# Moments of the layer norms taken in the stage ahead, and the last mixture of experts computed group by group

## What was changed

Layer norm: the last step of the stage ahead takes mean and variance of each batch with `bn_stats` and `bn_aggr` (`moments`), and the norm reads them; the first norm takes them itself, by groups. The table of the root is loaded at the end of the stage ahead.

```diff
+def moments(k, ch, dve, batches):
+    for n, b in enumerate(batches):
+        ch.go(dve.bn_stats(k.moment[:, n, :], k.x[:, b, :]))
+    ch.wait()
+    for n, b in enumerate(batches):
+        ch.go(dve.bn_aggr(k.mv[:, b, :], k.moment[:, n, :]))
+    ch.wait()
...
-            for h, s in enumerate(halves):
-                ch.done(dve.tensor_reduce(total[:, s], k.x[:, s, :], X, ALU.add))
...
+            for s in roots:
+                if not known:
+                    moments(k, ch, dve, range(s.start, s.stop))
+                dve.tensor_scalar(var[:, s], k.mv[:, s, 1], 1e-5, None, ALU.add).then_inc(var_ready, 1)
+            for g, s in enumerate(groups):
+                if g < len(roots):
+                    dve.wait_ge(std_ready, g + 1)
+                    ch.done(dve.reciprocal(inv[:, roots[g]], std[:, roots[g]]))
+                for b in range(s.start, s.stop):
+                    last = dve.tensor_scalar(rows_[:, b, :], k.x[:, b, :], k.mv[:, b, 0:1], inv[:, b:b + 1],
+                                             ALU.subtract, ALU.mult)
+                last.then_inc(xn_ready, 1)
```

```diff
-                    last = pe.matmul(ps[0:SQ, j, at:at + n], q1[:, j, :], ctxT[:, j, at:at + n],
+                    last = pe.matmul(ps[0:SQ, j, at:at + n], qT[:, b, :], ctxT[:, j, at:at + n],
...
-                pe.wait_ge(kept, b + 3)
...
+                    if t in (0, 4, 8, KT - 1):
+                        pe.wait_ge(kept, 4 * b + (9, 10, 11, 12)[(0, 4, 8, KT - 1).index(t)])
```

```diff
-            for half in range(2):
-                dve.wait_ge(k_high, half + 1)
-                low = kstack[64:128, 0, half * KHALF:(half + 1) * KHALF]
-                dve.tensor_tensor(low, kraw[64:128, half, :], low.bitcast(F32), ALU.subtract).then_inc(k_low, 1)
             dve.wait_ge(bound_full, 1)
...
             def batches(shifted):
-                block_queries(0)
-                if masked:
-                    mask_values(0)
...
+                        dve.wait_ge(added, b)
+                        moments(k, fin, dve, (b - 1,))
...
+            for half in range(2):
+                low_keys(0, half)
+                if half == 0:
+                    block_queries(0)
+            if masked:
+                mask_values(0)
             dve.wait_ge(numer_free, 1)
```

```diff
+            for e in range(E3):
+                up(e)
+                if e == COUNT:
+                    pe.wait_ge(ones_ready, 1)
...
+                if e == TURN:
+                    pe.wait_ge(weighted, 1)
+                    for g in range(TG):
+                        turn(g)
+            pick(0)
+            pick(1)
+            for n in range(STEPS):
+                g, e = divmod(n, E3)
+                if n + E3 < STEPS:
+                    up(n + E3)
+                if n + 2 < STEPS:
+                    pick(n + 2)
+                down(n)
+                if e == 1 and g:
+                    back(g - 1)
+                if e == E3 - 1:
+                    pe.matmul(py[:, g % 2, 0:NTG], b2[:, :], own[:, g * NTG:(g + 1) * NTG].bitcast(F32),
+                              start=False, stop=True).then_inc(y_full, 1)
+            back(TG - 1)
...
+            def down(n):
...
+                for ci in range(FC):
+                    pe.matmul(py[:, g % 2, 0:NTG], w2[:, e, ci, :], hidden[:, g % 2, e, ci, :],
+                              start=(e == 0 and ci == 0), stop=False)
...
+                dve.tensor_tensor(hidden[:, g % 2, e, :, :], hidden[:, g % 2, e, :, :],
+                                  pw[:, n % 2, 0:NTG].unsqueeze(1).to_broadcast([128, FC, NTG]), ALU.mult).then_inc(scaled, 1)
```

More of the change, by code:

```diff
@@ L162, in _, with layernorm @@
             ch.done(dve.tensor_scalar(k.negident[:, :], k.ident[0:H, 0:H], -1.0, None, ALU.mult))
-def layernorm(nc, k, tag, rows_to=None, loads=None, fills=None):
+def moments(k, ch, dve, batches):
[5 more added lines that the diff above has]
+    ch.wait()
+def layernorm(nc, k, tag, rows_to=None, loads=None, fills=None, known=True):
     with Scope(nc, tag) as c:
-        centred = c.sb("centred", [SQ, B, D])
-        square = c.sb("square", [SQ, B, D]) if rows_to is None else rows_to
-        total, mean, spread, var, std, inv = (c.sb(n, [SQ, B]) for n in "total mean spread var std inv".split())
+        rows_ = c.sb("rows", [SQ, B, D]) if rows_to is None else rows_to
+        var, std, inv = (c.sb(n, [SQ, B]) for n in "var std inv".split())
         turned = c.ps("turned", [128, TG, 512])
-        step, centred_ready, squared, var_ready, std_ready, xn_ready, turned_ready, copied = c.sems(
-            "step centred squared var std xn turned copied")
-        halves = [slice(h * B // 2, (h + 1) * B // 2) for h in range(2)]
+        step, var_ready, std_ready, xn_ready, turned_ready, copied = c.sems(
+            "step var std xn turned copied")
+        groups = [slice(g * BG, (g + 1) * BG) for g in range(TG)]
+        roots = [slice(0, B)] if known else groups
         block = c.block()
@@ L217, in _ @@
         def _(act):
[L218 to L223, removed]
+            if not known:
+                act.preload_act_table(ACT.Sqrt)
+            for n, s in enumerate(roots):
+                act.wait_ge(var_ready, n + 1)
                 act.activation(std[:, s], var[:, s], ACT.Sqrt).then_inc(std_ready, 1)
@@ L239, in loads @@
             sp.dma_start(bias[:, :], ins["L0_xattn_b"]).then_inc(w_in, 16)
-        layernorm(nc, k, "ln0", loads=loads)
+        layernorm(nc, k, "ln0", loads=loads, known=False)
         qT = c.sb("qT", [128, B, SQ])
-        q1 = c.sb("q1", [128, 2, SQ])
         ctxT = c.sb("ctxT", [128, 2, SK])
@@ L339, in outputs @@
                 last.then_inc(outed, 1)
+            pe.wait_ge(q_kept, TG)
             scores(0, 0, 0)
-            with pe.Fori(0, (B - 2) // 2) as i:
+            for i in range((B - 2) // 2):
                 scores(2 * i + 1, i, 1)
@@ L415, in adds @@
                                          ALU.mult, ALU.add).then_inc(added, 1)
+                dve.wait_ge(added, b + 3)
+                dve.bn_stats(k.moment[:, j, :], k.x[:, b, :]).then_inc(moment_step, 1)
+                dve.wait_ge(moment_step, 2 * b + 1)
+                dve.bn_aggr(k.mv[:, b, :], k.moment[:, j, :]).then_inc(moment_step, 1)
+                dve.wait_ge(moment_step, 2 * b + 2)
             inv_ready = c.sem("inv_ready")
+            moment_step = c.sem("moment_step")
             maxes(0, 0, 0)
-            with dve.Fori(0, (B - 2) // 2) as i:
+            for i in range((B - 2) // 2):
                 maxes(2 * i + 1, i, 1)
@@ L610, in place_free, with normals_dve @@
                 eng.wait_ge(self.peaked, 2 * old + kind // 2 + 1)
-    def keys_dve(self, dve, b, banks, between=(None, None)):
-        def normalize(ci):
+    def normals_dve(self, dve, b, banks):
+        for ci in range(3):
             a, m = KCHUNKS[ci]
@@ L765, in heads_attention, with _ @@
         KHALF = GROUPS // 2 * SK
+        @block.gpsimd
+        def _(pool):
+            for h in range(H):
+                g, p, j = h // GH, h % GH // 2, h % 2
+                at = 32 * g + (HD + 1) * j
+                pool.dma_start(wo2[at:at + HD, p, :], ins[f"wo{layer}"][h * HD:(h + 1) * HD, :]).then_inc(wo_in, 16)
         COLS = 16 * (3 + (2 if normed else 0))
@@ L1183, in _ @@
                 ch.done(dve.tensor_tensor(k.x[:, s, :], k.x[:, s, :], part[:, s, :], ALU.add))
+                moments(k, ch, dve, range(g * BG, (g + 1) * BG))
         @block.tensor
@@ L1273, in l2_ffn, with _ @@
         block = c.block()
+        @block.sync
+        def _(sp):
+            sp.wait_ge(cut, 3)
+            for part in range(2):
+                sp.dma_start(picker[part * E2:(part + 1) * E2, :, :].bitcast(F32), picked[:, :, :]).then_inc(picker_in, 16)
         @block.tensor
@@ L1457, in add @@
                                   ALU.add).then_inc(added, 1)
+                dve.wait_ge(added, g + 1)
+                moments(k, ch, dve, range(g * BG, (g + 1) * BG))
             dve.wait_ge(r_in, 32)
@@ L1976, in scale @@
                     ch.done(dve.tensor_tensor(k.x[:, s, :], k.x[:, s, :], rows_[:, s, :], ALU.add))
-            maker.keys_dve(dve, late[0], banks)
+                    moments(k, ch, dve, range(g * BG, (g + 1) * BG))
             def pick(g):
@@ L1983, in pick @@
                 dve.sem_inc(picked, 1)
+            maker.normals_dve(dve, late[0], banks)
             scale(0)
-            maker.keys_dve(dve, late[1], banks, (lambda: scale(1), lambda: scale(2)))
+            for n in (1, 2):
+                maker.largest_dve(dve, late[0], n)
+            maker.normals_dve(dve, late[1], banks)
+            scale(1)
+            scale(2)
             if more:
                 pick(0)
-                pick(1)
-            scale(3)
-            if more:
-                pick(2)
-                pick(3)
+                scale(3)
+                for g in range(1, TG):
+                    pick(g)
+            else:
```

(146 more changed lines are left out.)

343 lines of the change are left out of this document (90 added, 253 removed).

## The program it belongs to

```python
def _layernorm(x, axis=-1, eps=1e-05):
    m = jnp.mean(x, axis=axis, keepdims=True)
    v = jnp.var(x, axis=axis, keepdims=True)
    return (x - m) / jnp.sqrt(v + eps)
...
x = x + L0_xattn(_layernorm(x), ctx, mask)    # one head, a mask for each row
x = x + L0_ffn(_layernorm(x))                 # four rounds, 16 experts, the best one
x = x + L1_xattn(_layernorm(x), ctx)          # 16 heads
x = x + L1_ffn(_layernorm(x))                 # gated, with squared relu
x = x + L2_xattn(ctx, ctx, _layernorm(x), mask)
x = x + L2_ffn(_layernorm(x))                 # 64 experts, the best eight
x = x + L3_xattn(_layernorm(x), ctx)
x = x + L3_ffn(_layernorm(x))                 # 8 experts of 512 columns, gelu, the best two
...
# L3_ffn: h = gelu(x @ W1 + b1); y = h @ W2 + b2; out = y1 * w1 * keep1 + y2 * w2 * keep2
# keep: the row's position among those that chose the expert is below the capacity
```

## Baseline

| | before |
|---|---|
| median of 3 runs (lowest to highest) | 2509.19 us (2508.78 to 2511.66) |
| the profiled execution: its time, its span | 2497.96 us, 2496.2 us |
| TensorE matmul, share of the span | 85% |
| ScalarE | 58% |
| VectorE (DVE) | 52% |
| GpSimd | 10% |
| mean granted TensorE clock | 0.916 of full speed |

### Its profile

The page is one execution under the profiler, slowest core; times in us unless marked ns, Lnnn a source line. Parts: engine busy times, 40 slices in busy tenths (PEclk is TensorE's granted clock), DMA queues, the critical chain, the costliest instruction groups (busy, mean ns, idle before and its releaser), DMA issues. The chain is left out here.

```text
span 2496.2 us, 44542 instructions
## 1 busy us (share of the span) xinstructions
PE 2116.4 (85%) x17610; PEld 1451.4 (58%) x17610; DVE 1296.2 (52%) x1701; ACT 1457.8 (58%) x1766; POOL 239.8 (10%) x307
## 2 busy tenths in 40 slices
PE   4766988979889469999846999988956999976998
PEld 2543755847658246666534666655644666655886
DVE  4553443334333466666467777754456666643111
ACT  2334446445554558888735888875435888862333
POOL 1005023141330400000010000010010000000000
PEclk9996999979989779999968999998978999986999
DMA  5758446355463548788235777831036778710000
GB/s 173 226 178 282 169 157 227 113 190 196 159 232 112 169 111 186 187 186 187 66 83 123 186 186 186 186 79 35 0 81 145 185 187 186 186 47 1 26 17 22
DMA packets 119703, 352.73 MB, mean 141 GB/s; under 512 B 20122, under 2 KB 54800, under 8 KB 118896
## 3 DMA queue, kind: packets, MB, share of 16 engines
q1 hardware_dynamic: 105568, 321.35, 47.4%
q0 software_dynamic: 13936, 28.59, 4.0%
HBM read 257.58 MB, written 91.23 MB: 140 GB/s over the span
## 5 line engine op out<-in xcount | busy, mean ns | idle before, releaser
L947 ACT ACTIVATE a_probs<-a_score 128x1200 f32<-128x1200 f32 x768 | 858.0, 1169 | 203.4 <-PE a_score L860 203.4
L860 PE MATMUL a_score<-a_qstack,a_kstack 128*128 128x400 f32 x2304 | 552.2, 372 | 56.9 <-DVE a_qstack L1030 56.0
L860 PEld LDWEIGHTS a_score<-a_qstack,a_kstack 128*128 128x128 f32 x2304 | 379.9, 190 | 226.9 <-issue 177.1
L822 PE MATMUL a_numer<-a_probs,a_v 128*18 128x200 f32 (+1 forms) x9216 | 470.9, 335 | 0.0
L822 PEld LDWEIGHTS a_numer<-a_probs,a_v 128*18 128x18 f32 (+1 forms) x9216 | 228.2, 97 | 184.2 <-issue 88.1
L1021 DVE TENSOR_TENSOR a_kstack<-a_kraw,a_kstack 64x2888 fp32r<-64x2888 f32 x90 | 284.8, 3164 | 2.8
L1030 DVE TENSOR_TENSOR a_qstack<-a_qrep,k_groupmask 128x1600 fp32r<-128x1600 f32 x48 | 87.6, 1825 | 173.5 <-PE a_score L860 144.4
L1016 DVE CAST a_kstack<-a_kraw 128x2888 fp32r<-128x2888 f32 x90 | 149.8, 1665 | 10.7 <-DVE a_own L1081 9.3
L1572 ACT ACTIVATE f3d_hidden<-f3d_ph,f_b 128x400 f32<-128x400 f32 x128 | 76.1, 594 | 116.5 <-PE f3d_ph L1530 109.2
L1782 PEld LDWEIGHTS f0r_ph<-f0r_xsT,f0r_w 128*128 128x128 f32 x896 | 119.3, 198 | 30.0 <-issue 12.0
L1782 PE MATMUL f0r_ph<-f0r_xsT,f0r_w 128*128 128x128 f32 x896 | 123.1, 282 | 8.9 <-DVE f0r_xsT L1963 8.9
(11 more groups left out here) (370 smaller groups left out, 2754.2 us busy)
## 6 DMA issues: line engine op xcount, KB each, us to landing
a_kraw<-keys SPq DMA_DIRECT2D x384, 361.0 KB, 7.2
values<-kv_vst SPq DMA_DIRECT2D x32, 1296.0 KB, 5.5
a_v<-values SPq DMA_DIRECT2D x48, 864.0 KB, 5.8
keys<-kv_made SPq DMA_DIRECT2D x48, 722.0 KB, 5.3
l0a_ctxT<-in_ctxT SPq DMA_DIRECT2D x16, 722.0 KB, 6.4
kv_ctxT<-in_ctxT SPq DMA_DIRECT2D x16, 722.0 KB, 8.2
l0a_ctx<-in_ctx SPq DMA_DIRECT2D x16, 704.0 KB
l0a_mask<-in_mask_BxSxS_ik SPq DMA_DIRECT2D x16, 564.1 KB
```

Of the source, the lines that this page charges most:

```text
L822: last = pe.matmul(numer[32 * g:32 * g + PC, p * 2 * SQ:(p + 1) * 2 * SQ], v[0:rows(t), j, t, (2 * g + p) * PC:(2 * g + p + 1) * PC], prob ...
L860: last = pe.matmul(to, kstack[:, j, g * SK + t * 128:g * SK + (t + 1) * 128], qstack[:, j, g * GH:(g + 1) * GH, :], start=True, stop=not s ...
L947: act.activation(probs[:, n % NP, :].rearrange("p (g q) -> p g q", g=SPAN), slot_ps[:, n % 2, :, 0:GQ], ACT.Exp, scale=HSCALE).then_inc(ex ...
```

## On the chip

Change in run time: -4.2%.

| | before | after |
|---|---|---|
| median (lowest to highest) | 2508.99 us (2506.59 to 2511.66) | 2403.23 us (2401.71 to 2410.39) |
| ratio to before, 95% interval | | 0.9584 (0.9562 to 0.9606) |
| span of the profiled execution | 2496.2 us | 2402.5 us |
| mean granted TensorE clock | 0.916 | 0.93 |

What follows compares the result with a forecast made beforehand. No single engine was taken to bound the kernel, but fixed stretches in which TensorE mostly stands. Terms of 46 + 28 - 10 + 36 + 16 + 4 = 120 us gave 2389 us, range 2358 to 2424.

Steps and rivals of the forecast that it cites:

- Last mixture: Last stage: experts start right after the router matmuls, about 34 us, and down-projections take 24 us less; net 46 us.
- Norms: Layer norms with known moments: 6.5 us less in each of four ahead of feed-forward stages, 2 in the first; 28 us.
- moments: Statistics at stage ends: cost about 0.6 us behind each attention, 2 to 3 behind the others, 10 us in all.
- Begins of the attentions: Start of three attentions: no small loads ahead, low keys and queries ahead of the branch; 12 us each, 36 us.
- The branch: Attention begins: with low keys and queries ahead of VectorE's branch, TensorE's own branch overlaps them; about 7 us each.
- The freed barrier: Attention begins: without GpSimd's sixteen small loads the body waits for keys alone; about 7 us each.
- First attention: First stage: TensorE's waits for whole copies and the query copy shrink, 1 us in each of 16 batches, 16 us.
- Rounds: Rounds were forecast to give 4 us; the prediction says no more about them.
- The strongest way to slower: Statistics delay keys by 3 us in 48 attention batches and expert weights arrive late: 2525 us; chance of slower 0.02.

## Review

### Why the prediction was right or wrong

The time came out at 2403 us where 2389 was forecast with a range of 2358 to 2424: 106 us gained instead of 120. The main cause of the gain is the order of work, not the shorter norm. In the last mixture the experts now start 5.3 us after the router matmuls instead of 40.0; with the old mixture put back alone the kernel took 2430.3 us instead of 2403.2, and 32.1 us more in that stage. In the three attentions a branch passes while VectorE works; with the old order put back alone the kernel took 2425.6 us, and 25.1 us more in the attentions. The forecast counted a net 18 us for the norms, of which nothing can be found; its range was wide enough to bear that.

- **Last mixture, forecast -46 us without its norm.** Measured 39.8 (34.7 and 5.1). The largest term, the 34 us of routing ahead of the experts, was right: 34.7. Measured from start to start of TensorE's instructions, the down-projections gained 22 us (111.9 to 89.8), forecast 24; picks, biases and turns back took 15.6 of the expert part (12.0, 2.2 and 1.4), forecast 16; the store gave 2.9, forecast 4. Not in the sum were 2.2 us for the counts and turns of the routing, which now stand among the experts, and 2.1 us by which the up-projections became slower (88.2 to 90.2). And a term was missing: all weights are now loaded from the norm's block, and the barrier behind it waits until SyncE has issued 27 loads, which takes 13.3 us. With the loads of five experts moved behind the barrier the kernel took 2394.2 us and this stage 6.3 us less.
- **Norms, forecast -28 us, and moments +10.** This step failed: 6.5 us had been counted as gained ahead of each feed-forward stage. The norm's own work shrank as forecast where it was undisturbed, from 12.4 to 6.45 us up to the last copy ahead of the last mixture, but with the old norm and no statistics operations the kernel took 2398.8 us, as fast as with them. Beside that run, the next block begins 3.5, 6.0, 2.8 and 1.0 us earlier after the norm's begin in the four places, 13.3 us together and not 26. Ahead of the last mixture SyncE's loads hold the barrier; ahead of l2_ffn, the stage of 64 experts, GpSimd's fills hold up the new norm's copies; and ahead of the attentions the keys' loads end the wait (ScalarE stood 4.81 us for them). What is left is paid back by the moments: ahead of l1_ffn, the gated stage, the 5.9 us saved in the norm came back as 5.3 us at that stage's end, four groups of 0.87 us for statistics and 0.38 us for their means, where 2 to 3 us had been allowed. Behind an attention they cost about 0.5 us (2.1 us from the last sum to the next norm, 1.6 without them), where 0.6 had been forecast. The 2 us of the first norm don't show either: its stage took 168.7 us with the old norm and 168.5 to 172.7 with the new. The forecast had seen that the attentions wait for keys, but had not asked the same of the other stages.
- **Begins of the attentions, forecast -36 us.** The size was right, 11.5, 12.4 and 11.3 us, but the halves were not, and their errors cancelled. The branch was forecast at 7 us in each attention; the new order around it is worth 8.4 on average, by the run with the old order put back. That TensorE's own branch would overlap was right, and it became shorter too: from reading the flag to the branch's end TensorE took 9.8 us before and 4.1 after. The freed barrier was forecast at 7 us and is worth 3.4, by the traces: with the small loads back in the norm's block alone, the body began 14 us later, yet ScalarE's cast of the queries only 3.8 us later, since it stands behind the cast of the second half of the keys.
- **First attention, forecast -16 us.** Right in mechanism: 1 us in each batch was forecast and 0.9 us measured, -13.3 us for the stage. With whole copies back the kernel took 2420.6 us, and 19.0 us more in this stage; that this is more than the 13.3 is not explained. VectorE now waits 40.3 us for loads of the mask in the middle batches, and TensorE 14.3 us for the context, which may be why no more came of it; that was not tested.
- **Rounds, forecast -4 us.** The size can't be told: -3.8 us in the two traces, but the stage took 650.9 to 657.5 us in kernels that don't differ in it, all below the 661.3 of before.
- **The strongest way to slower**, statistics that delay the keys and weights that come late, did not happen: without the moments the attentions were 0.9 to 2.1 us shorter, in some 390, while attention 1 varies from 385.3 to 388.3 us between kernels that don't differ in it; and the weights were not waited for, TensorE being busy for all of the 25.45 us of the first group's up-projections.

### What to carry to other kernels

Before a block is shortened, look at what releases the next one: a load, the queue that issues loads, or another engine's fills may hold the barrier, and then the saved time is waited away. Work that nothing needs at once, low halves of operands, matmuls of the first group, belongs behind the instruction that starts a long latency, here a flag read or a routing chain, so that the latency passes beside it. Where a flag is read, look also at which loads are under way then: here the new order put the next keys' loads behind the branch, and the instructions it waited for came sooner. A moved computation is paid where it lands: at the end of l1_ffn all 5.3 us of the moments were on the path.

### What the runs showed of the hardware

- A branch on a value read from SBUF cost VectorE 9.5 to 9.7 us of idle time (in three attentions, in the kernel before and with its order put back) and nothing when some 8 us of VectorE's work are queued ahead of it: the flag is read at 865.2 us, VectorE works until 873.35, and the first instruction behind the branch starts at 873.38.
- In those six cases the next keys, 2.9 MB, were issued 5 us ahead of the branch, and the last packet of instructions had landed 7.6 to 8.0 us after it; in the changed kernel, where the keys are issued behind the branch, 2.2 to 2.6 us after it. That the keys in the queues delay the instructions is read from this, and was not run by itself. The Trainium skill, Runtime: NRT & Kernel Launch, section Instruction fetch mechanics, says that a taken branch whose target is outside the current window has to fetch it before execution goes on. The packets agree with such a stall.
- SyncE's issue of one load took 0.33 to 0.71 us in the norm's block of the last mixture, 13.3 us for 27, and the barrier behind the block waited for it: the next block began 0.88 us after the last issue.
- Ahead of l2_ffn, in the changed kernel, beside GpSimd's fills, VectorE's smallest operation of the norm took 1.78 us and its 16 scaled copies 7.90 us; ahead of the last mixture, with GpSimd idle, the same took 0.17 and 4.19:

```profile
1635.66 1.80 POOL L1262 MEMSET f_picked<- 64x2048 f32 x1 [370.51 <-POOLq L94]
1635.71 1.78 DVE L210 TENSOR_SCALAR ln2f_var<-k_mv 100x16 f32<-100x16 f32 x1 [1.27 <-PEq L94]
...
1638.06 7.90 DVE L216 TENSOR_SCALAR ln2f_rows<-k_x,k_mv,ln2f_inv 100x128 f32<-100x128 f32 x16
```

  The small operation ends 0.03 us behind GpSimd's fill (1637.49 and 1637.46). Of the 16 copies only the first two are long, 1.91 and 2.51 us, and each ends 0.08 us behind one of GpSimd's next two instructions (1639.89 and 1642.31); the other 14 take 0.33 us each. The Trainium skill, SBUF — State Buffer, section SBUF: two separate sides, describes a pair of ports that GpSimd and some operations of VectorE share: whichever starts first holds it for its whole instruction, and the other is blocked. The rows agree.
- One `bn_stats` of 100x128 took 0.29 us and one `bn_aggr` 0.18 us.
